# Layer 2 attention: the gathers, the sum over experts and the layer norm move into the chunk products' pipeline

**Profiler page.** How to read it: one execution, slowest core, us unless ns; L and a number is a source line. 1 busy time by engine, 2 the same in 40 slices (tenths; PEclk the granted TensorE clock), 3 DMA queues, 4 the chain that set the end, 5 groups by cost and what they waited for, 6 DMA issues and landing times. The chain is left out here.

```text
span 3136.4 us, 41743 instructions
## 1 busy us (share of the span) xinstructions
PE 2184.1 (70%) x14085; PEld 1311.0 (42%) x14085; DVE 1689.5 (54%) x4280; ACT 1174.3 (37%) x1926; POOL 1086.8 (35%) x1484
## 2 busy tenths in 40 slices
PE   3857341659967999229961996428828789769999
PEld 3431121434434677115531994227613444324444
DVE  5999755267545233225545442562326677455555
ACT  2769120137751233122310553202204556624444
POOL 4758310032112465540005000105055341137666
PEclk9985665879988999658865555557958899889999
DMA  3542201122201366110012000002243331032330
GB/s 79 137 103 81 81 3 35 33 31 35 40 1 33 110 180 177 49 50 7 10 37 54 0 0 1 2 27 85 76 60 51 47 54 23 2 96 57 61 57 15
DMA packets 141257, 162.93 MB, mean 52 GB/s; under 512 B 50738, under 2 KB 110813, under 8 KB 138637
## 3 DMA queue, kind: packets, MB, share of 16 engines
q1 hardware_dynamic: 116236, 114.78, 16.3%
q0 software_dynamic: 14656, 43.15, 5.0%
q10 hardware_dynamic: 10176, 2.62, 0.6%
HBM read 106.89 MB, written 32.97 MB: 45 GB/s over the span
## 5 line engine op out<-in xcount | busy, mean ns | idle before, releaser
L1452 ACT ACTIVATE l3a_pT<-l3a_ps_s 128x1024 f32<-128x1024 f32 x160 | 163.1, 1025 | 121.3 <-PE l3a_ps_s L1338 121.1
L983 ACT ACTIVATE l1a_pT<-l1a_ps_s 128x1024 f32<-128x1024 f32 x160 | 161.5, 1023 | 69.2 <-PE l1a_ps_s L898 67.9
L673 POOL TENSOR_TENSOR l3f_act<-l3f_act,l3f_wb 128x512 f32<-128x512 f32 x128 | 172.2, 1345 | 10.2
L1324 PE MATMUL l3a_ps_m<-l3a_kT,l3a_qT 57*128 57x384 bf16 (+3 forms) x512 | 130.1, 324 | 63.0 <-DMA l3a_qT<-l3a_mT 26.3
L613 ACT ACTIVATE l3f_up<-l3f_ps_u,l3f_b 128x512 f32<-128x512 f32 x128 | 87.9, 687 | 213.8 <-PE l3f_ps_u L564 213.8
L631 DVE TENSOR_SCALAR l3f_gate<-l3f_ps_g,l3f_b 128x512 f32<-128x512 f32 x128 | 96.2, 751 | 128.9 <-PE l3f_ps_g L561 128.9
L561 PE MATMUL l3f_ps_g<-xT,l3f_w 128*128 128x512 f32 x256 | 132.0, 597 | 11.4 <-DMA l3f_wb<-l3f_rows_dram 11.4
L574 PE MATMUL l3f_ps_y<-l3f_act,l3f_w 128*128 128x512 f32 x256 | 131.4, 596 | 0.8 <-POOL l3f_act L673 0.7
L564 PE MATMUL l3f_ps_u<-xT,l3f_w 128*128 128x512 f32 x256 | 131.6, 596 | 0.0
L3703 DVE SCALAR_TENSOR_TENSOR l1f_act<-l1f_ps_u,l1f_w,l1f_gate 128x256 f32<-128x256 f32 x132 | 63.9, 484 | 119.6 <-ACT l1f_gate L3681 119.6
L663 POOL TENSOR_SCALAR l3f_up<-l3f_up 128x512 f32<-128x512 f32 x128 | 78.5, 614 | 131.2 <-ACT l3f_up L613 129.6
(11 more groups left out here) (755 smaller groups left out, 6017.4 us busy)
## 6 DMA issues: line engine op xcount, KB each, us to landing
l3f_wb<-l3f_rows_dram SPq DMA_DIRECT2D x7, 2048.0 KB, 14.9
l0s_x_dram<-l0s_part SPq DMA_DIRECT2D x16, 384.0 KB, 2.6
l2f_w<-L_w SPq DMA_DIRECT2D x8, 768.0 KB, 4.6
l3a_kT<-l3a_part SPq DMA_DIRECT2D x96, 64.0 KB
table_y<-l1f_y SPq DMA_DIRECT2D x44, 128.0 KB, 1.8
l1a_qT<-l1a_q_turned SPq DMA_DIRECT2D x84, 64.0 KB
l3a_qT<-l3a_part SPq DMA_DIRECT2D x84, 64.0 KB
l0f_spread<-l0f_rows_dram SPq DMA_DIRECT2D x8, 512.0 KB
```

The lines of the kernel that those rows point to most:

```text
L673: pool.tensor_tensor(act_out[:, s % RING, :], act_out[:, s % RING, :], wb[:, b % 2, e, :], ALU.mult)\
L983: act.activation(pT[:, g % 2, u, :, :], ps_s[:, n % 2, :, :], ACT.Exp, scale=SCALE)\
L1324: pe.matmul(ps_m[:, par, at:at + w], qT6[rows(par, k), i, p, t * P:(t + 1) * P], kT6[rows(par, k), i, p, 0:w], start=(at, p) == items[0][0 ...
L1452: act.activation(pT[:, g % 2, u, :, :], ps_s[:, n % 2, :, :], ACT.Exp, scale=SCALE)\
```

**Old kernel.**

| what | value |
|---|---|
| median of 3 runs | 3158.97 us (3134.65 to 3159.01) |
| the profiled execution's own time | 3138.1 us |
| span of the profile | 3136.4 us |
| busy, share of the span | TensorE (PE) 70%, VectorE (DVE) 54%, ScalarE (ACT) 37%, GpSimd (POOL) 35% |
| first gather of the layer norm | at 1272.7 us |
| chunk products, first and last copy into `kdiag` | at 1420.6 and 1613.9 us |

**Task.**

```python
x = x + _L1_ffn_ref(_layernorm(x, axis=-1), ...)      # ys + sum over 2 experts of weight * output
x = x + _L2_attn_ref(_layernorm(x, axis=-1), ...)

qkv = jnp.einsum('bsd,de->bse', x, W_in)
q_in, k_in, v_in = jnp.split(qkv, [D, 2 * D], axis=-1)
ctrl = jnp.einsum('bsd,de->bse', x, W_ctrl) + b_ctrl
alpha_in, beta_in, og_in = ctrl[..., :H], ctrl[..., H:2 * H], ctrl[..., 2 * H:]      # H = 4 heads
q = _l2norm(_dwconv_silu(q_in, w_q).reshape(B, S, H, HD))     # depthwise, 4 taps, causal
k = _l2norm(_dwconv_silu(k_in, w_k).reshape(B, S, H, HD))
v = _dwconv_silu(v_in, w_v).reshape(B, S, H, HD)
alpha = jax.nn.sigmoid(alpha_in) * 0.98 + 0.01
beta = jax.nn.sigmoid(beta_in)
og = jax.nn.sigmoid(og_in)
```

**Modification.** The call of `layernorm` at the end of layer 1 is dropped. Inside `chunk_products`, GpSimd gathers one sequence ahead, VectorE adds the gathered rows and takes the statistics two sequences ahead (`combine`, `x_stats`), GpSimd normalises, TensorE turns the block and ScalarE copies it to `xT`. Queries and keys are projected once; ScalarE then scales the result by the first tap and VectorE adds the other three (`add_taps`). Values keep the four products. The gate weights are repeated on the host, so that two products give alpha and beta on 128 partitions directly. Two of the four copies into `kdiag` go to ScalarE, and three VectorE operations on constants drop out. The loops over sequences are unrolled.

In the diff, a line "..." stands for lines left out, among them all of the old code, which is shown above; `x_stats` is the old `block_stats`.

```diff
-def chunk_products(core, name, A, store):
+def chunk_products(core, name, A, store, table_rows):
...
+            def fetch(b):
+                if b >= 2:
+                    pool.wait_ge(S["combined"], b - 1)
+                for t in range(TPB):
+                    for k in range(2):
+                        at = b * TPB + t
+                        pool.indirect_dma_start(out=y[:, b % 2, k, t, :], out_offset=None,
+                                                in_=core.table_y[0:table_rows, :],
+                                                in_offset=bass.IndirectOffsetOnAxis(ap=core.slots[:, k, at:at + 1], axis=0),
+                                                bounds_check=table_rows - 1, oob_is_err=False)\
+                            .then_inc(fetched[b % 2], 16)
+            def normal_x(b):
+                pool.wait_ge(S["x_var"], b + 1)
+                pool.tensor_tensor(rstd[:, :], rstd[:, :], core.neghalf[:, 0:TPB], ALU.pow)
+                pool.drain()
+                pool.tensor_tensor(shift[:, :], shift[:, :], rstd[:, :], ALU.mult)
+                pool.drain()
+                if b:
+                    pool.wait_ge(S["x_turned"], b)
+                for t in range(TPB):
+                    last = pool.tensor_scalar(xn[:, t, :], core.x[:, b * TPB + t, :], rstd[:, t:t + 1],
+                                              shift[:, t:t + 1], ALU.mult, ALU.add)
+                last.then_inc(S["xn_ready"], 1)
+            fetch(0)
             pool.memset(kdiag[:, :, :], 0.0)
+            pool.memset(a_in[:, :], 0.0)
+            pool.memset(a_start[:, :], 0.0)
+            pool.memset(zero[:, :], 0.0)
             pool.drain()
             pool.sem_inc(S["const_ready"], 1)
+            fetch(1)
+            normal_x(0)
+            for b in range(1, BATCH):
+                if b + 1 < BATCH:
+                    fetch(b + 1)
+                normal_x(b)
...
         @block.tensor
         def _(pe):
...
+            def turn_x(b):
+                pe.wait_ge(S["xn_ready"], b + 1)
+                if b:
+                    pe.wait_ge(S["silu_done"], 3 * b)
+                for t in range(TPB):
+                    last = pe.transpose(ps[:, V, t * P:(t + 1) * P], xn[:, t, :], core.ident[:, :])
+                last.then_inc(S["x_turned"], 1)
+            def project(b, s):
+                if s == K:
+                    pe.wait_ge(S["x_copied"], b + 1)
+                    if b:
+                        pe.wait_ge(S["k_summed"], b)
+                elif b:
+                    pe.wait_ge(S["q_summed"], b)
+                pe.matmul(ps[:, s, :], w_in[:, s, :], tokens(b), start=True, stop=True).then_inc(S["projected"], 1)
+            def convolve_v(b):
+                pe.wait_ge(S["x_copied"], b + 1)
+                for j in range(4):
+                    last = pe.matmul(ps[:, V, j:SEQ], w_taps[:, j, :], tokens(b)[:, 0:SEQ - j],
+                                     start=(j == 0), stop=(j == 3))
+                last.then_inc(S["v_ready"], 1)
+            def products_of(b):
+                another = b + 1 < BATCH
+                if another:
+                    turn_x(b + 1)
+                pe.wait_ge(S["square_done"], 2 * b + 2)
+                if b:
+                    pe.wait_ge(S["r_copied"], b)
+                for n in range(2):
                     for t in range(TPB):
...
+                        at = (n * TPB + t) * RHEADS
+                        last = pe.matmul(ps[:, 7, at:at + RHEADS], sq[:, n, t * P:(t + 1) * P], ones4[:, :],
                                          start=True, stop=True)
                 last.then_inc(S["ss_ready"], 1)
+                if b:
+                    pe.wait_ge(S["all_read"], b)
+                pe.matmul(ps[:, 3, :], w_gate[:, 0, :], tokens(b), start=True, stop=True).then_inc(S["alpha_ready"], 1)
+                pe.matmul(ps[:, 4, :], w_gate[:, 1, :], tokens(b), start=True, stop=True).then_inc(S["beta_ready"], 1)
                 pe.wait_ge(S["recip_ready"], b + 1)
                 pe.transpose(ps[0:32, 7, P:2 * P], nrm[:, :], core.ident[:, :]).then_inc(S["r_turned"], 1)
...
+                if another:
+                    project(b + 1, K)
                 pe.wait_ge(S["r_copied"], b + 1)
...
+                if b:
+                    pe.wait_ge(S["kq_normed"], b)
+                for n in range(2):
                     for t in range(TPB):
...
+                        last = pe.matmul(ps[:, 5 + n, t * P:(t + 1) * P], pick_r[:, n * TPB + t, :], rT[:, :],
                                          start=True, stop=True)
                 last.then_inc(S["expanded"], 1)
                 if another:
...
+                    project(b + 1, Q)
+                pe.wait_ge(S["gates_done"], 2 * b + 1)
+                pe.matmul(ps[:, 3, :], w_og[:, :], tokens(b), start=True, stop=True).then_inc(S["og_ready"], 1)
                 if another:
...
+                    convolve_v(b + 1)
+                pe.wait_ge(S["og_done"], b + 1)
+                pe.wait_ge(S["gates_done"], 2 * b + 2)
+                pe.wait_ge(S["kdiag_v"], b + 1)
+                pe.wait_ge(S["kdiag_a"], b + 1)
                 for c in range(CHUNKS):
                     last = pe.matmul(ps[:, 3 + c // 8, (c % 8) * 64:(c % 8 + 1) * 64], kdiag[:, c, :],
                                      kq_n[:, :, c * CHUNK:(c + 1) * CHUNK], start=True, stop=True)
                 last.then_inc(S["prod_ready"], 1)
...
+            pe.wait_ge(S["loaded"], ALL)
+            turn_x(0)
+            project(0, K)
+            project(0, Q)
+            pe.wait_ge(S["taps_ready"], 1)
+            convolve_v(0)
+            for b in range(BATCH):
+                products_of(b)
         @block.scalar
         def _(act):
...
+            def copy_x(b):
+                act.wait_ge(S["x_turned"], b + 1)
+                act.activation(tokens(b), ps[:, V, :], ACT.Copy).then_inc(S["x_copied"], 1)
+            def scale_first(b, s):
+                n = 1 - s
+                act.wait_ge(S["projected"], 2 * b + n + 1)
+                if b:
+                    act.wait_ge(S["ss_ready"], b)
+                act.activation(conv[:, n, :], ps[:, s, :], ACT.Identity, scale=taps[:, s, 0:1], bias=zero[:, 0:1])\
+                   .then_inc(S["scaled"], 1)
+            def functions_of(b):
+                another = b + 1 < BATCH
+                u = b % 2
+                if b >= 2:
+                    act.wait_ge(S["k_read"], b - 1)
+                act.wait_ge(S["k_summed"], b + 1)
+                act.activation(qkv_s[:, u, K, :], conv[:, 0, :], ACT.Silu).then_inc(S["silu_done"], 1)
+                act.wait_ge(S["q_summed"], b + 1)
+                act.activation(qkv_s[:, u, Q, :], conv[:, 1, :], ACT.Silu).then_inc(S["silu_done"], 1)
+                act.wait_ge(S["v_ready"], b + 1)
+                act.activation(qkv_s[:, u, V, :], ps[:, V, :], ACT.Silu).then_inc(S["silu_done"], 1)
+                act.wait_ge(S["silu_done"], 3 * b + 3)
+                for n, s in enumerate((K, Q)):
                     act.activation(sq[:, n, :], qkv_s[:, u, s, :], ACT.Square).then_inc(S["square_done"], 1)
+                if another:
+                    copy_x(b + 1)
                 act.wait_ge(S["ss_ready"], b + 1)
+                if b:
+                    act.wait_ge(S["r_turned"], b)
                 act.activation(nrm[:, :], ps[:, 7, 0:32], ACT.Sqrt).then_inc(S["norm_ready"], 1)
...
+                act.wait_ge(S["alpha_ready"], b + 1)
+                if b:
+                    act.wait_ge(S["l_ready"], b)
+                act.activation(alpha[:, :], ps[:, 3, :], ACT.Sigmoid, bias=b_gate[:, 0:1]).then_inc(S["gates_done"], 1)
+                act.wait_ge(S["beta_ready"], b + 1)
+                act.activation(beta[:, :], ps[:, 4, :], ACT.Sigmoid, bias=b_gate[:, 1:2]).then_inc(S["gates_done"], 1)
+                if another:
+                    scale_first(b + 1, K)
+                act.wait_ge(S["og_ready"], b + 1)
+                act.activation(store.og[:, b * SEQ:(b + 1) * SEQ], ps[:, 3, :], ACT.Sigmoid, bias=bog[:, 0:1])\
+                   .then_inc(S["og_done"], 1)
+                if another:
+                    scale_first(b + 1, Q)
+                act.wait_ge(S["kq_normed"], b + 1)
+                if b:
+                    act.wait_ge(S["prod_ready"], b)
+                for h in (2, 3):
+                    rows = slice(32 * h, 32 * h + 32)
+                    last = act.activation(kdiag[rows, :, 32 * h:32 * h + 32], chunks(kq_n[rows, 0, :]), ACT.Copy)
+                last.then_inc(S["kdiag_a"], 1)
             act.wait_ge(S["loaded"], ALL)
...
+            act.wait_ge(S["const_ready"], 1)
+            copy_x(0)
+            scale_first(0, K)
+            scale_first(0, Q)
+            for b in range(BATCH):
+                functions_of(b)
         @block.vector
         def _(dve):
...
+            def combine(b):
+                dve.wait_ge(fetched[b % 2], 128 * (b // 2 + 1))
```

(140 more changed lines are left out.)

82 lines of the change are left out of this document (6 added, 76 removed).

**Outcome.** The changed kernel takes 3014.76 us, median of 4 runs (3013.49 to 3022.56); the kernel before takes 3156.76 us beside it, median of 4. The profiled execution took 3013.7 us where the one before took 3138.1 us, so the two traces have 124 of the 142 us between the medians; all runs of the kernel before, those beside the experiments included, spread from 3130.7 to 3167.7 us, and the profiled one lies low among them.

What follows compares the result with a forecast made beforehand. It took the layer norm as bound by GpSimd's gathers, then the chunk products by TensorE. Start -85 us, seven periods -10 to +10, last two sequences some 8 saved: about -90, so 3064 us, 3030 to 3105 8 times in 10.

Steps and rivals of the forecast that it cites:

- The start: Ahead of the chunk products: first `kdiag` copy at about 1335 instead of 1420.6 us, or -85 us.
- the period: Chunk products' loop, one sequence: 26 to 29 us after about 27.5, so seven periods change by -10 to +10 us.
- the chain: In a chunk-product period: tap additions, SiLU, squares, norms, next sequence's additions ahead of `kq_n`, holding it at 26 to 29 us.
- The engines' terms: Work per sequence in the chunk products: TensorE 19 to 20 us, VectorE about 20.5, GpSimd 8 of gathers plus some norm.
- The last two sequences: End of the chunk products: no additions to do there, some 8 us more saved.
- The way to the other side: Chunk products: TensorE's clock nearer 0.50 than 0.87, 41 us a sequence, about 3195 us; slower by over 1%: chance 0.04.
- The sum of -90 us: Whole change: -85 us at the start, -10 to +10 in seven periods, some 8 us saved in the last two sequences.

**Why the prediction was right on the way and too small in the amount.**

The main cause of the measured outcome is the overlap: with the gathers, additions and norm put back as a stage ahead, and all else of the change kept, the kernel took 3088.9 instead of 3014.8 us. That is 74 of the 142 us between the medians, and 77.5 of the 124 us between the spans of the traces. By place, the 124 us are 91.5 at the start, 26.3 in the seven periods and 5.9 behind the last of them.

The start was said to gain 85 us, the first copy into `kdiag` moving from 1420.6 to about 1335. The first operation on `kq_n` (the normalised keys and queries), just before it, moved from 1419.2 to 1327.7, by 91.5 us. With the layer norm put back ahead it stood at 1407.7, so 80.0 us of this are the overlap and 11.5 the rest: 1.3 us because the stage ahead began and ended that much earlier in that execution, the other 10 by the shorter start of the pipeline itself. This step was right.

The step that failed is the period: "the chain should hold it at 26 to 29 us", so that seven periods change by -10 to +10 us. They changed by -26.3 us, to an average of 23.7. The engines' terms were near (TensorE 20.1 us busy, 19 to 20 expected; VectorE 19.2, 20.5 expected), TensorE's in part by luck, as its clock fell from 0.87 to 0.78; the chain was named and never added up. It put tap additions, SiLU, squares, norms and the next additions one behind the other. In the trace the 6.2 us from the last tap addition (to 1385.11) to the norm (1391.33) lie under 5.8 us of VectorE's own operations, and of the 4 us of the next sequence's additions and statistics all but 1.4 us lie under TensorE's expansion of the norms. What is left is 15.6 us in which VectorE never waits, 1.0 us of norm, a wait of 3.10 us for the turned norm behind the gates' products, and 4.2 us to the next `kq_n`: 23.86 us. It is a loop through two engines and not VectorE's work alone: with the layer norm ahead again VectorE had 15.7 instead of 19.2 us to do, and the period fell only to 22.9 us.

The period did not fall because the taps left TensorE, as one would read from the change. With the queries' and keys' products put back there, the kernel took 3011.5 us, 3 us less with overlapping spreads, and in the traces the stretch from the first gather to the next stage was 7.4 us shorter. The loop then ran 22.9 us a sequence, bound by TensorE at a granted clock of 0.93. In the changed kernel VectorE has the taps to add, and TensorE waits 3.6 us a sequence; its products behind that ran at half clock, 1.2 of 2.4 GHz (the second gate's 1.91 us against 1.02). The clock is the smaller part of that: with this wait filled by products that nobody reads, the squares' sums fell from 3.57 to 1.95 us and the kernel still took 3014.6 us, as the gates then waited 1.6 us for VectorE. The Trainium skill's page "TensorE: Matmul & The Clock Gate" says in its section "What's actually happening" that the throttled clock is the default and activity lifts it; the traces agree in part: 0.96 with TensorE busy 22.6 of 23.0 us and 0.78 with 20.1 of 23.7, but 0.76 in the last period with the products put back, where it was busy 26.4 of 26.8 us.

What did shorten the period is known only in part. Unrolling the loops alone left four periods at 27.2 us. The values' products ahead of the chunk products alone gave 26.1 us, the expanded gates alone 26.3, from 27.4; together with unrolled loops, the overlap and two `kdiag` copies on ScalarE they gave 22.9. The sum of the two parts is 2.4 of 4.5 us, so the rest comes only in combination or from what was not run alone, as the two `kdiag` copies on ScalarE and the three dropped operations; how it divides was not separated. In TensorE's rows 2.6 of the 4.5 us are busy time (25.1 to 22.5 us a sequence, at a clock of 0.93 instead of 0.87) and 1.9 are waits.

The last two sequences were to save 8 us for having no additions. One of them took 22.56 instead of 23.88 us, the other 23.86, so about 1 us: without additions VectorE waited 2.56 and 3.87 us for the expanded norms. Not foreseen were the 5.9 us by which the stretch behind the last `kq_n` got shorter, from 21.7 to 15.8 us. The kernel with the layer norm put back ahead also has them (15.4 us there), and the expanded gates alone, in the kernel before, gave 4.2 of them (17.5 us).

The way to the other side, a lower granted clock, came half true: 0.78 after 0.87. But TensorE had waits to spare, and a sequence paid only what the slow gates added, not 41 us. Its price was not added up either: seven periods of 41 instead of 27.4 us are 95 us more, which with the 85 us gained gives about 3169 us and not 3195.

Last, the base. The sum of -90 us was read from an execution of 3138.1 us and taken from the median of 3159, which gives 3069 and not the 3064 that was said. From 3138.1 the measured -124 us lead to 3013.7, the profiled time after; so of the 49 us between forecast and median some 34 are the sum's, and the rest the base's 21 less the slip of 5.

**What to carry to other kernels.**

A stage that one engine paces while the others idle is worth nearly its full length under a pipeline in which that engine is free: 80 of about 110 us here, less what the pipeline then pays. The new period has to be added up along the queue of the engine that will be the longest, with each answer it waits for; what fits under a wait or under that queue costs nothing, as all but 1.4 of 4 us of additions did here. Work taken off one engine pays only if the engine that takes it over does not become the one that holds the loop: the taps on VectorE made this stretch 7.4 us longer in the traces. The waits that it leaves can also slow the work that stays, so look at the granted clock and at one known product before counting the saving.

**What the runs showed of the hardware.**

The same loop on the same data ran at two speeds within one execution: in the kernel before with unrolled loops, periods of 27.2 us at a clock of 0.87 became 30.3 us at 0.78, with the sixteen products that expand the norms taking 3.78 instead of 2.29 us. Seven such periods would be 22 us, enough for most of the spread of the runs of the kernel before (3130.7 to 3167.7 us); no trace of one of its long runs was taken, so this is argued, not shown. The mean granted clocks of its runs fit: 0.783 in the one of 3130.7 us and 0.775 in the one of 3167.7 us.

A short wait does not slow the same products each time. Behind the same 1.40 us wait for the squares their sums took 2.5 to 2.8 us in the kernel before and 1.95 us in most periods with the expanded gates alone. The two products after them took about 3.9 us in both.
